# Edge network of a graph layer: layer 1 in fp32 on two 64-row halves of the array, layer 2 split in every superblock

**Trace summary.** The page is one execution under the profiler, slowest core; times in us unless marked ns, Lnnn a source line. Parts: engine busy times, 40 slices in busy tenths (PEclk is TensorE's granted clock), DMA queues, the critical chain, the costliest instruction groups (busy, mean ns, idle before and its releaser), DMA issues. The chain is left out here.

```text
span 1793.1 us, 35812 instructions
## 1 busy us (share of the span) xinstructions
PE 1570.9 (88%) x11528; PEld 1316.4 (73%) x11529; DVE 1311.8 (73%) x2331; ACT 1055.1 (59%) x1413; POOL 1083.0 (60%) x1023
## 2 busy tenths in 40 slices
PE   0299999999999999999999994999820999999896
PEld 0288888888888888888888882666620889888785
DVE  8388888888888888888888882567643666675664
ACT  4388888888888888888888871232200334433332
POOL 4377777777777777777777750055552355454454
PEclk9999999999999999999999996999955999999998
DMA  7665665656556566565665644244223355655554
GB/s 234 180 160 150 155 157 149 161 151 156 155 150 162 150 156 155 150 162 149 158 154 151 160 109 144 83 146 165 87 98 131 83 107 85 127 103 93 99 114 64
DMA packets 136025, 246.71 MB, mean 138 GB/s; under 512 B 21636, under 2 KB 92679, under 8 KB 135978
## 3 DMA queue, kind: packets, MB, share of 16 engines
q0 software_dynamic: 59136, 131.08, 30.5%
q1 hardware_dynamic: 63912, 100.26, 21.2%
q10 hardware_dynamic: 12932, 14.85, 2.6%
HBM read 200.74 MB, written 45.36 MB: 137 GB/s over the span
## 5 line engine op out<-in xcount | busy, mean ns | idle before, releaser
L332 POOL DMA_INDIRECT edge_ghs<-scaled_h,edge_src x784 | 759.7, 969 | 246.9 <-issue 238.2
L560 PE MATMUL edge_p<-edge_w2f,edge_hid 128*128 128x256 f32 x1568 | 354.6, 379 | 0.0
L560 PEld LDWEIGHTS edge_p<-edge_w2f,edge_hid 128*128 128x128 f32 x1568 | 298.2, 190 | 49.6 <-issue 0.3
L1189 POOL DMA_INDIRECT out<-exp_y,exp_index x116 | 194.8, 1679 | 226.3 <-DVE exp_y L1296 192.2
L439 DVE SCALAR_TENSOR_TENSOR edge_p<-edge_p,edge_ghs 128x1024 f32<-128x1024 f32 x196 | 241.5, 1232 | 114.5 <-ACT edge_p L360 114.5
L360 ACT ACTIVATE edge_p<-edge_p 128x1024 f32<-128x1024 f32 x196 | 197.6, 1008 | 173.7 <-PE edge_p L564 105.1
L446 DVE TENSOR_TENSOR edge_mlo<-edge_p,edge_mhi 128x1024 f16<-128x1024 f32 x196 | 239.0, 1219 | 12.2 <-ACT edge_mhi L366 11.9
L539 PE MATMUL edge_p<-edge_xs,edge_w1hi 128*128 128x512 f32 x392 | 171.5, 438 | 77.6 <-DVE edge_xs L426 76.2
L562 PE MATMUL edge_p<-edge_w2hi,edge_hhi 128*128 128x256 f32 x784 | 238.7, 305 | 0.0
L564 PE MATMUL edge_p<-edge_w2hi,edge_hlo 128*128 128x256 f32 x784 | 220.8, 282 | 0.0
L563 PE MATMUL edge_p<-edge_w2lo,edge_hhi 128*128 128x256 f32 x784 | 220.1, 281 | 0.0
(11 more groups left out here) (198 smaller groups left out, 3362.2 us busy)
## 6 DMA issues: line engine op xcount, KB each, us to landing
edge_x<-in_rbf SPq DMA_DIRECT2D x196, 256.0 KB
exp_rows<-lists SPq DMA_DIRECT2D x30, 520.0 KB, 4.2
edge_ghs<-scaled_h,edge_src POOLq DMA_INDIRECT x784, 2.8
norm_x<-in_x SPq DMA_DIRECT2D x7, 896.0 KB, 11.2
scaled_h<-norm_h ACTq DMA_DIRECT2D x7, 896.0 KB, 4.0
node_x<-in_x SPq DMA_DIRECT2D x7, 896.0 KB, 5.5
node_h<-scaled_h SPq DMA_DIRECT2D x7, 896.0 KB, 9.9
out<-node_x SPq DMA_DIRECT2D x7, 896.0 KB, 4.3
```

Of the source, the lines that this page charges most:

```text
L332: nc.gpsimd.indirect_dma_start(out=ghs[u][:, t, :], out_offset=None, in_=scaled_h, in_offset=bass.IndirectOffsetOnAxis(ap=src[:, column:co ...
L560: last = mm(out, hid[:, c, edge], w2f[:, c, :], start=False, stop=end)
L1189: nc.gpsimd.indirect_dma_start(out=out, out_offset=bass.IndirectOffsetOnAxis(ap=index[:, t:t + 1], axis=0), in_=y[:, t, :], in_offset=None ...
```

**Old kernel.**

| | before |
|---|---|
| median of three runs | 1796.6 us (1793.23 to 1800.22) |
| profiled execution | 1794.84 us, span 1793.1 us |
| TensorE (PE) busy | 1570.9 us, 88% |
| weight loads (PEld) busy | 1316.4 us, 73% |
| VectorE (DVE) busy | 1311.8 us, 73% |
| ScalarE (ACT) busy | 1055.1 us, 59% |
| GpSimd (POOL) busy | 1083.0 us, 60% |
| granted TensorE clock, mean | 0.954 |

**Reference program.**

```python
gate = sigmoid(silu(rbf @ W1 + b1) @ W2 + b2)      # rbf [100000, 64], W1 [64, 256], W2 [256, 256]
msg  = gate * h[src]                               # h = layernorm(x), [6250, 256]
aggr = segment_sum(msg, dst, num_segments=6250)    # dst is sorted
x    = x + h + silu(concat([h, aggr]) @ U1 + c1) @ U2 + c2
# then x + moe(layernorm(x)): 8 experts, the best two per row
```

**Change tried.** Layer 1 becomes two fp32 matmul calls per superblock: the first 128 columns of W1 with the input copy on rows 0 to 63, the last 128 with the copy on rows 64 to 127. The rounding and the remainder of the inputs go. Layer 2 takes the split path in every superblock, with two buffers each for `hhi` and `hlo`; even superblocks still write SiLU's result to `hid`, from which the parts are now made.

```diff
-        w1f = a.sb("w1f", [P, D])
-        w1hi, w1lo = a.sb("w1hi", [P, D], F32R), a.sb("w1lo", [P, D], F32R)
+        w1f = a.sb("w1f", [P, P])
...
-            sp.dma_start(w1f[0:NRBF, :], w1).then_inc(consts_in, 16)
-            sp.dma_start(w1f[NRBF:P, :], w1).then_inc(consts_in, 16)
+            sp.dma_start(w1f[0:NRBF, :], w1[:, 0:P]).then_inc(consts_in, 16)
+            sp.dma_start(w1f[NRBF:P, :], w1[:, P:D]).then_inc(consts_in, 16)
...
             def silu(k, u, first):
                 act.wait_ge(l1_done, k + 1)
-                if not first:
-                    act.wait_ge(l2_done, k - 1)
+                if not first and u == 0:
+                    act.wait_ge(lo_done, k - 1)
...
-                nc.scalar.activation(hhi[:], p1[:], ACT.Copy).then_inc(hi_done, 1)
+                rows = p1 if u == 1 else hid
+                nc.scalar.activation(hhi[u][:], rows[:], ACT.Copy).then_inc(hi_done, 1)
...
-            def round_x(k, u, first, loaded):
-                act.wait_ge(x_in[(u // 2) % 2], loaded)
-                if not first:
-                    act.wait_ge(l1_done, k - 1)
-                part = xr[(u // 2) % 2][:, (u % 2) * SUP:(u % 2 + 1) * SUP]
-                nc.scalar.activation(xs[u % 2][:], part, ACT.Copy).then_inc(xhi_done, 1)
...
-                if u % 2 == 1:
-                    round_hi(k, u % 2, start < 2)
+                round_hi(k, u % 2, start < 2)
...
-            def split_x(k, u):
-                dve.wait_ge(xhi_done, k + 1)
-                part = xr[(u // 2) % 2][:, (u % 2) * SUP:(u % 2 + 1) * SUP]
-                nc.vector.tensor_tensor(xs[u % 2][NRBF:P, :], part[NRBF:P, :], xs[u % 2][NRBF:P, :].bitcast(F32),
-                                        ALU.subtract).then_inc(x_split, 1)
...
-                nc.vector.tensor_tensor(hlo[:], p1[:], hhi[:].bitcast(F32), ALU.subtract)\
+                rows = p1 if u == 1 else hid
+                nc.vector.tensor_tensor(hlo[u][:], rows[:], hhi[u][:].bitcast(F32), ALU.subtract)\
                     .then_inc(lo_done, 1)
...
-            def layer1(k, u, first, nth):
-                pe.wait_ge(x_split, k + 1)
+            def layer1(k, u, first, loaded):
+                pe.wait_ge(x_in[(u // 2) % 2], loaded)
                 if not first and u % 2 == 0:
-                    pe.wait_ge(lo_done, nth)
+                    pe.wait_ge(lo_done, k)
                 elif not first:
                     pe.wait_ge(silu_done, k)
                 for c in range(DC):
-                    cols = slice(c * P, (c + 1) * P)
-                    mm(p1[:, c, :], w1hi[:, cols], xs[u % 2][:], start=True, stop=False)
-                    last = mm(p1[:, c, :], w1lo[:, cols], xs[u % 2][:], start=False, stop=True)
+                    half = slice(c * NRBF, (c + 1) * NRBF)
+                    last = mm(p1[:, c, :], w1f[half, :], xr[(u // 2) % 2][half, (u % 2) * SUP:(u % 2 + 1) * SUP],
+                              start=True, stop=True)
                 last.then_inc(l1_done, 1)
...
-            def layer2(k, u, first, nth):
-                if u % 2 == 1:
-                    pe.wait_ge(lo_done, nth)
-                else:
-                    pe.wait_ge(silu_done, k + 1)
+            def layer2(k, u, first):
+                pe.wait_ge(lo_done, k + 1)
...
-                        if u % 2 == 0:
-                            last = mm(out, hid[:, c, edge], w2f[:, c, :], start=False, stop=end)
-                        else:
-                            mm(out, hhi[:, c, edge], w2hi[:, c, :], start=False, stop=False)
-                            mm(out, hhi[:, c, edge], w2lo[:, c, :], start=False, stop=False)
-                            last = mm(out, hlo[:, c, edge], w2hi[:, c, :], start=False, stop=end)
+                        hi, lo = hhi[u % 2][:, c, edge], hlo[u % 2][:, c, edge]
+                        mm(out, hi, w2hi[:, c, :], start=False, stop=False)
+                        mm(out, hi, w2lo[:, c, :], start=False, stop=False)
+                        last = mm(out, lo, w2hi[:, c, :], start=False, stop=end)
```

More of the change, by code:

```diff
@@ L254, in edges @@
         xr = [a.sb(f"x{i}", [P, 2 * SUP]) for i in range(2)]
-        xs = [a.sb(f"xs{i}", [P, SUP], F32R) for i in range(2)]
         hid = a.sb("hid", [P, DC, SUP])
-        hhi = a.sb("hhi", [P, DC, SUP], F32R)
-        hlo = a.sb("hlo", [P, DC, SUP], F32R)
+        hhi = [a.sb(f"hhi{i}", [P, DC, SUP], F32R) for i in range(2)]
+        hlo = [a.sb(f"hlo{i}", [P, DC, SUP], F32R) for i in range(2)]
         mhi = [a.sb(f"mhi{i}", [P, ST * D], F16) for i in range(4)]
@@ L272, in edges @@
         weights_split = a.sem("weights_split")
-        x_split = a.sem("x_split")
         l1_done = a.sem("l1_done")
@@ L289, in edges @@
         extra_added = a.sem("extra_added")
-        xhi_done = a.sem("xhi_done")
         prep = a.sem("prep")
@@ L309, in load @@
                 if not first:
-                    sp.wait_ge(x_split, 2 * q - 2)
+                    sp.wait_ge(l1_done, 2 * q - 2)
                 cols = bass.ds(q * (2 * SUP), 2 * SUP)
@@ L366, in round_msg, with step @@
                 nc.scalar.activation(mhi[u][:], p2[u % 2][:].rearrange("p t d -> p (t d)"), ACT.Copy).then_inc(mhi_done, 1)
-            def round_x(k, u, first, loaded):
-                act.wait_ge(x_in[(u // 2) % 2], loaded)
-                if not first:
-                    act.wait_ge(l1_done, k - 1)
-                part = xr[(u // 2) % 2][:, (u % 2) * SUP:(u % 2 + 1) * SUP]
-                nc.scalar.activation(xs[u % 2][:], part, ACT.Copy).then_inc(xhi_done, 1)
-            def step(k, u, start, loaded):
-                if loaded is not None:
-                    round_x(k + 1, (u + 1) % 4, start < 1, loaded)
+            def step(k, u, start):
                 silu(k, u % 2, start < 2)
-                if u % 2 == 1:
-                    round_hi(k, u % 2, start < 2)
+                round_hi(k, u % 2, start < 2)
                 if start >= 2:
@@ L384, in step @@
                     tanh(k - 1, (u - 1) % 2)
-            round_x(0, 0, True, 32)
             for k in range(8):
-                step(k, k % 4, k, 32 * ((k + 1) // 4 + 1))
+                step(k, k % 4, k)
             with act.Fori(2, NS // 4 - 1) as i:
                 for u in range(4):
-                    step(i * 4 + u, u, 8, i * 32 + (64 if u == 3 else 32))
+                    step(i * 4 + u, u, 8)
             for k in range(NS - 4, NS):
-                step(k, k % 4, 8, 32 * ((k + 1) // 4 + 1) if k + 1 < NS else None)
+                step(k, k % 4, 8)
             round_msg(NS - 2, (NS - 2) % 4, False)
@@ L407, in _ @@
             dve.wait_ge(consts_in, 16 * NCONST)
-            split_weight(nc.vector, chain, w1hi[:], w1lo[:], w1f[:])
             split_weight(nc.vector, chain, w2hi[:], w2lo[:], w2f[:])
@@ L421, in _, with lo @@
             dve.wait_ge(weights_split, 1)
-            def split_x(k, u):
-                dve.wait_ge(xhi_done, k + 1)
-                part = xr[(u // 2) % 2][:, (u % 2) * SUP:(u % 2 + 1) * SUP]
-                nc.vector.tensor_tensor(xs[u % 2][NRBF:P, :], part[NRBF:P, :], xs[u % 2][NRBF:P, :].bitcast(F32),
-                                        ALU.subtract).then_inc(x_split, 1)
-            def lo(k, u, first, nth):
-                dve.wait_ge(hi_done, nth)
+            def lo(k, u, first):
+                dve.wait_ge(hi_done, k + 1)
                 if not first:
                     dve.wait_ge(l2_done, k - 1)
-                nc.vector.tensor_tensor(hlo[:], p1[:], hhi[:].bitcast(F32), ALU.subtract)\
+                rows = p1 if u == 1 else hid
+                nc.vector.tensor_tensor(hlo[u][:], rows[:], hhi[u][:].bitcast(F32), ALU.subtract)\
                     .then_inc(lo_done, 1)
@@ L486, in extra, with step @@
                         dve.wait_ge(extra_added, before + j + 1)
-            def step(k, u, start, filled, nth, ahead=True):
-                if ahead:
-                    split_x(k + 1, (u + 1) % 4)
+            def step(k, u, start, filled):
                 if start >= 2:
                     onehot(k - 2, (u - 2) % 4, start < 4)
-                if u % 2 == 1:
-                    lo(k, u, start < 2, nth)
+                lo(k, u % 2, start < 2)
                 if start >= 2:
@@ L505, in fills @@
                 return 16 * ST * (s // 4 + 1)
-            split_x(0, 0)
             for k in range(8):
-                step(k, k % 4, k, fills(k - 1), (k + 1) // 2)
+                step(k, k % 4, k, fills(k - 1))
             with dve.Fori(2, NS // 4 - 1) as i:
                 for u in range(4):
-                    step(i * 4 + u, u, 8, i * (16 * ST) + (0 if u == 0 else 16 * ST), i * 2 + (u + 1) // 2)
+                    step(i * 4 + u, u, 8, i * (16 * ST) + (0 if u == 0 else 16 * ST))
             for k in range(NS - 4, NS):
-                step(k, k % 4, 8, fills(k - 1), (k + 1) // 2, k + 1 < NS)
+                step(k, k % 4, 8, fills(k - 1))
             low_msg(NS - 2, (NS - 2) % 4, False)
```

(12 more changed lines are left out.)

**Outcome.** The edit hardly moved the run time (+0.46%).

The changed kernel takes 1807.03 us, the median of 20 runs (1795.23 to 1822.58); the kernel before takes 1796.99 us in as many (1792.88 to 1802.5). The ratio is 1.0046, with a 95% interval of 1.0024 to 1.0067: slower, by a little less than half a per cent. Two of the changed kernel's runs, both at 1822 us, lie over 1.5% above its fastest and are left out of the ratio. The forecast was 1807 us. The profiled execution of the changed kernel took 1795.44 us, at the short end of its runs, so its trace shows the mechanism and not all of its cost.

The account below looks back on a forecast made before the run. TensorE was taken to bound the edges stage: layer 1 adds 0.72 us per pair, layer 2 saves 0.58, net 0.14 over 98 pairs, +14 us, less a little for shorter preparation: 1807 us, range 1730 to 1855.

Parts of the forecast that it names:

- Layer 2: TensorE, edges stage: splitting even superblocks too makes bias, layer 2 and window 3.78 us in both, 0.58 us less per pair.
- Layer 1: TensorE, edges stage: four 512-column instructions take three 0.43 us slots plus start gap, 1.38 us; 0.72 us more per pair.
- the strongest way to a faster kernel: Layer 1's array halves run fully side by side, 0.86 us; kernel ends about 1733 us; chance of faster overall 0.35.
- The other rival: All four layer 1 instructions run in turn, 1.72 us; kernel about 1875 us; chance of slower overall 0.43.
- 0.14 longer: TensorE, edges stage: net of layer 1 and layer 2 per pair of superblocks, +14 us over 98 pairs.
- VectorE and ScalarE about even: Both engines' work comes out about even: rounding and subtracting of x goes, that of hidden rows doubles.
- The chain of hidden rows, remainder and messages: The longer chain, now in every superblock, just fits; a faster TensorE would run into it near 4.75 us per superblock.

**Why the time was right and the reason wrong.**

**The main cause.** The change frees TensorE, but another engine of the edges stage was just as slow. GpSimd fetches the rows of h in four gathers (indirect DMAs) per superblock of 512 edges, one every 1.28 us before the change, 5.12 us per superblock, against TensorE's 5.09. Before, TensorE held the pace, and GpSimd lived on its lead: its first gather started 24.9 us before the first message, its last 12.6 us before the last. With every fourth gather left out that kernel took 1796.5 us, as with all. After, the lead is used up and the gathers hold the pace: without every fourth one the changed kernel fell from 1807.0 to 1778.4 us. And the change makes them slower. Its new subtraction in even superblocks (the remainder of the hidden rows) reads both inputs from SBUF for 1.22 us, and a gather that starts meanwhile ends about 0.82 us after the subtraction (it takes up to 1.98 us instead of 0.95). The extra time of all gathers went from 18.7 to 31.1 us. With the hidden rows left in PSUM, so that this subtraction has one input there, the kernel took 1772.4 us, and the extra time was 3.3 us; with only the wait that this needs, and the rows in SBUF, it took 1808.1 us. So the loss of 10 us, and a gain of 23 us that could have been had, hang on where one operand of one VectorE instruction lies.

The Trainium skill, "SBUF — State Buffer", section "Who interferes with whom", says that a VectorE instruction with two SBUF inputs contends with a GpSimd instruction that reads SBUF. The traces agree, the gather being one that reads its row numbers from SBUF: of 71 gathers that started under the subtraction from SBUF 53 were stretched, of 90 under the one from PSUM none.

**Layer 2, put at 0.58 us less per pair of superblocks by taking the split path in both: right.** Bias and layer 2 now take 3.26 to 3.30 us from start to start; before it was 3.90 in even and 3.30 in odd superblocks.

**Layer 1, put at 1.38 us, three slots of 0.43 and a start gap: this step failed.** It measured 1.06 us, against 1.02 before. The four instructions start in two pairs 0.52 us apart, so the halves work fully side by side; this is the case that the forecast named as the strongest way to a faster kernel. It was itself priced too low: a slot takes about 0.53 us and not 0.43, two of them 1.06 and not 0.86. (The other rival, all four in turn at 1875 us, left out the start gap that the 1.38 has; with it the same sum gives about 1895.) Also not foreseen was a pause of 0.18 us between the starts of the last window matmul (these sum the messages by target node) and layer 1, where window matmuls follow each other by 0.03. In all an undisturbed pair of superblocks takes TensorE 9.78 us at the shortest and 9.85 by the median instead of 10.18; the forecast had it 0.14 longer. Over 98 pairs that is 32 to 39 us less, where +14 was put in.

The Trainium skill, "TensorEngine Tiling (Array Packing)", section "Key Properties", says that different tiles can run in parallel and that a change of the tiling mode drains the engine. The paired starts agree with the first; the pause of 0.18 us fits the second, but no run here isolates it.

**VectorE and ScalarE about even: right as sums, not as a conclusion.** In the edges stage VectorE's busy time fell from 858.8 to 810.3 us and ScalarE's rose from 830.7 to 838.1. The sum missed that a VectorE instruction can cost another engine time: the subtraction of x that went had stretched gathers by 9.6 us, the one that came by 26.5. The chain of hidden rows, remainder and messages was said to bind near 4.75 us per superblock. With every fourth gather left out the pace was 4.99, and TensorE still waited for the messages in every second superblock; whether the chain alone could run at 4.75 was not measured.

**GpSimd left out: the second step that failed.** The profile showed it only 60% busy over the whole kernel, but its gathers ran through the edges stage with nothing but 0.30 us of issue between them. Median length and issue alone are 4 x (0.946 + 0.30) = 4.98 us per superblock, so even unstretched gathers allowed a gain of (5.09 - 4.98) x 196 = 22 us by this estimate, and some us more as GpSimd's lead is used up; the 1733 us named for a layer 1 side by side, 64 us less, was out of reach. The kernel with hidden rows in PSUM gained 23 us.

So 1807 us was luck, two errors against each other: a layer 1 priced too high, and a GpSimd that was not priced at all. What stays open: the profiled execution of the changed kernel was one of its shortest, so the stretch in its longer runs was not seen directly; a close relative, the kernel with the wait alone, had 38.9 us of extra gather time in an execution of 1811.4 us. The changed kernel's runs scatter over 27 us, those of the kernel with rows in PSUM over 5; that the scatter comes from how gathers and subtractions fall together is likely, not shown. In the kernel with rows in PSUM 4.96 us per superblock remain, within 0.03 us of TensorE's own 4.93, and messages waited for a gather only three times, 1.7 us in all. Yet GpSimd's lead fell from 27.4 to 4.1 us there, so in a longer stage the gathers would bind again.

**What to carry to other kernels.**

Before you price a relief of the busiest engine, work out the pace of every engine in that stage, issue gaps included; an engine with a low share over the kernel can be next in line within 1%. Where GpSimd issues indirect gathers, look at the lengths of single gathers and at what VectorE runs at their starts: keep long VectorE instructions with two SBUF inputs out of that stage, or leave one operand in PSUM. A forecast that hits the time still has to be held against the trace; here the engine named as the limit was the wrong one.

**What the runs showed of the hardware that was not expected.**

- Two fp32 matmuls of 64 rows and 512 columns, on the two halves of the array, start together (8 ns apart); the four instructions of both take 1.06 us up to the next matmul.
- An indirect gather of 0.946 us on GpSimd takes up to 1.98 us when it starts under a VectorE subtraction of 1.22 us with both inputs in SBUF, and stays at 0.94 to 0.96 under the same subtraction with one input in PSUM. Under the former a stretched gather ends about 0.82 us after the subtraction; those left alone started in its first 0.06 us or its last 0.2 us.
- That subtraction in four pieces of 0.42 us, which overlap, takes 1.43 us instead of 1.22, and gathers get in between the pieces.
